# Gates and values of a vision tower: through memory in lots of four tiles instead of copies between partitions

### What is the reference?

```python
z = (u @ W_lin.T + b_lin).transpose(0, 2, 1)
z = conv_general_dilated(z, conv_w, ...)[..., :L] + conv_b[None, :, None]   # 3 taps
xs = [z[:, i * d:(i + 1) * d] for i in range(ORDER)]
v = z[:, ORDER * d:] + u.transpose(0, 2, 1)
...
for i in range(ORDER):
    v = v + softmax(xs[i], axis=1) * _fft_conv(h[i][None], v, Bmat[i])
```

### Which lines change?

Each lot (four tiles for steps 0 to 3, then the pairs 16-17 and 18-19) is written from `stage` to a tensor in device memory, row by row, by one DMA. When that has landed, three DMAs, one for each channel group, read it into `X3`. All of them are issued by SyncE, lot after lot. A staging slot is free again when its lot is written. The last pair still moves by nine direct DMAs (two on SyncE's queue, four on ScalarE's, three on GpSimd's). GpSimd issues no other moves. The warm-up matmuls at the seam go from 3 + 3 + 4 + 2 to 2 + 2 + 2 + 1, and the six spreading blocks on ScalarE are placed elsewhere.

```diff
@@ -113,6 +113,7 @@
         ones_sb = sb("ones_sb", [128, 128])
         scratch = nc.dram_tensor("filter_rows", [ORDERS, D + 1, PITCH], F32, kind="Internal").ap()
 
+        tokens = nc.dram_tensor("token_rows", [SLOTS * POS, GROUPS * (ORDERS + 1) * DG], F32, kind="Internal").ap()
         toep0_sb = sb("toep0_sb", [128, DG * ROWS])
         toep = [toep0_sb[0:ROWS, :].rearrange("p (a b) -> p a b", b=ROWS), sb("toep1_sb", [ROWS, DG, ROWS])]
 
@@ -164,7 +165,7 @@
         warm = coefT[:, :, :].rearrange("p a b -> p (a b)")
 
 
-        WARM_START, WARM_MOVE = 2, (3, 3, 4, 2)
+        WARM_START, WARM_MOVE = 2, (2, 2, 2, 1)
 
 
         warm_ready = sem("warm_ready")
@@ -198,8 +199,10 @@
         gate_ready = sem("gate_ready")
         gate_last = sem("gate_last")
         vtok_ready = sem("vtok_ready")
-        moved = [sem(f"moved{k}") for k in range(4)]
-        moved_pool = [sem(f"moved_pool{k}") for k in range(4)]
+        written = [sem(f"written{p}") for p in range(TILES // 2)]
+        moved = sem("moved")
+        moved_last = sem("moved_last")
+        moved_pool = sem("moved_pool")
         moved_act = sem("moved_act")
         env_exp = sem("env_exp")
         filt_step = sem("filt_step")
@@ -236,7 +239,7 @@
 
 
         BACK = {1: [0], 2: [1], 3: [2, 3]}
-        BLOCKS_AT = {(2 + n // 3, n % 3 * 2): [n] for n in range(ORDERS * GROUPS)}
+        BLOCKS_AT = {(1, 1): [0], (2, 0): [1], (2, 1): [2], (3, 0): [3], (3, 1): [4], (4, 0): [5]}
 
         def back(g, c):
             return [STEPS[g][k] for k in BACK.get(c, []) if 0 <= g and k < len(STEPS[g])]
@@ -274,9 +277,8 @@
                 queue.wait_ge(tok_ready, TILES)
             elif step:
 
-                p = (t - BATCH * (2 if step > SPARE_STEPS[0] else 1)) // 2
-                queue.wait_ge(moved[p % 4], 16 * sum(SP_PARTS[k] for k in range(p % 4, p + 1, 4)))
-                queue.wait_ge(moved_pool[p % 4], 16 * sum(POOL_PARTS[k] for k in range(p % 4, p + 1, 4)))
+                before = t - BATCH * (2 if step > SPARE_STEPS[0] else 1)
+                queue.wait_ge(written[[before in ts for ts in LOTS].index(True)], 16)
 
         def strips(queue, i):
 
@@ -302,24 +304,45 @@
 
 
 
+
         PARTS = [(j, g) for j in range(TILE_IMAGES) for g in range(GROUPS)]
-        POOL_PARTS = {p: 3 for p in range(len(PAIRS))}
-        ACT_PARTS = {len(PAIRS) - 2: 3, len(PAIRS) - 1: 3}
-        SP_PARTS = {p: len(PARTS) - POOL_PARTS.get(p, 0) - ACT_PARTS.get(p, 0) for p in range(len(PAIRS))}
+        LAST = len(PAIRS) - 1
+        LOTS = [ts for ts in STEPS[:-2]] + PAIRS[2 * (len(STEPS) - 2):LAST]
+        SP_LAST, ACT_LAST, POOL_LAST = PARTS[:2], PARTS[2:6], PARTS[6:]
         DVE_SCALES = STEPS[-2][0]
 
-        def move(queue, p, parts, signal):
-
-
-            if 2 * p < DVE_SCALES:
-                queue.wait_ge(gate_ready, 2 * p + 2)
+        def staged_all(queue, last):
+
+            if last < DVE_SCALES:
+                queue.wait_ge(gate_ready, last + 1)
             else:
-                queue.wait_ge(gate_last, 2 * p + 2 - DVE_SCALES)
-            queue.wait_ge(vtok_ready, 2 * p + 2)
-            t0 = 2 * p
-            if TILE_IMAGES * (t0 + 2) > late_slots:
+                queue.wait_ge(gate_last, last + 1 - DVE_SCALES)
+            queue.wait_ge(vtok_ready, last + 1)
+
+        ROW = GROUPS * (ORDERS + 1) * DG
+
+        def write_rows(queue, k):
+            ts = LOTS[k]
+            staged_all(queue, ts[-1])
+            dst = bass.AP(tokens.tensor, ts[0] * ROWS * ROW, [[ROW, ROWS], [ROWS * ROW, len(ts)], [1, ROW]])
+            queue.dma_start(dst, staged(ts[0])[:, 0:len(ts)].rearrange("p t g a d -> p t (g a d)")).then_inc(written[k], 16)
+
+        def read_rows(queue, k):
+            queue.wait_ge(written[k], 16)
+            s0, n = LOTS[k][0] * TILE_IMAGES, len(LOTS[k]) * TILE_IMAGES
+            if s0 + n > late_slots:
 
                 queue.wait_ge(toep_made, ORDERS * GROUPS)
+            for g in range(GROUPS):
+                src = bass.AP(tokens.tensor, s0 * POS * ROW + g * (ORDERS + 1) * DG,
+                              [[ROW, POS], [POS * ROW, n], [1, (ORDERS + 1) * DG]])
+                queue.dma_start(X3[g * POS:(g + 1) * POS, s0:s0 + n].rearrange("p b a d -> p b (a d)"),
+                                src).then_inc(moved, 16)
+
+        def move_last(queue, parts, signal):
+            staged_all(queue, TILES - 1)
+            queue.wait_ge(toep_made, ORDERS * GROUPS)
+            t0 = 2 * LAST
             for j, g in parts:
                 queue.dma_start(
                     X3[g * POS:(g + 1) * POS, TILE_IMAGES * t0 + j:TILE_IMAGES * (t0 + 1) + j + 1:TILE_IMAGES]
@@ -384,8 +407,10 @@
             sp.dma_start(rows[0:1], filt_sb[127:128, 1]).then_inc(filt_saved, 16)
             for i in range(ORDERS):
                 strips(sp, i)
-            for p in range(len(PAIRS)):
-                move(sp, p, PARTS[:SP_PARTS[p]], moved[p % 4])
+            for k in range(len(LOTS)):
+                write_rows(sp, k)
+                read_rows(sp, k)
+            move_last(sp, SP_LAST, moved_last)
             for p in range(len(PAIRS)):
                 added(sp, p)
                 sp.dma_start(out[:, 2 * p:2 * p + 2, :], h[:, 2 * p:2 * p + 2, :]).then_inc(stored, 16)
@@ -433,10 +458,7 @@
                         if g + 3 < len(STEPS) and t == STEPS[g][len(STEPS[g + 3]) - 1]:
                             rsqrt(g + 3, mv_ready, ve_ready, rstd_ready)
                         softmax_scale(t)
-                        if t % 2:
-                            move(pool, t // 2, PARTS[len(PARTS) - POOL_PARTS[t // 2]:], moved_pool[t // 2 % 4])
-            for p in range(DVE_SCALES // 2, len(PAIRS)):
-                move(pool, p, PARTS[len(PARTS) - POOL_PARTS[p]:], moved_pool[p % 4])
+            move_last(pool, POOL_LAST, moved_pool)
             for g in range(len(STEPS)):
                 rsqrt(g, mv2_ready, ve2_ready, rstd2_ready)
 
@@ -521,8 +543,7 @@
                         if t >= AHEAD + 2 * BATCH:
                             load(t)
 
-            for p, n in ACT_PARTS.items():
-                move(act, p, PARTS[SP_PARTS[p]:SP_PARTS[p] + n], moved_act)
+            move_last(act, ACT_LAST, moved_act)
 
             def vT_evac(t):
                 act.wait_ge(vT_ready, t + 1)
@@ -903,14 +924,11 @@
             for k in range(2):
                 pe.wait_ge(gate_last, TILES - DVE_SCALES - 1 + k)
                 warm_up(WARM_MOVE[k + 1])
-            for k in (3, 0, 1, 2):
-                if k == (len(PAIRS) - 1) % 4:
-
-                    warm_up(WARM_MOVE[3])
-                pe.wait_ge(moved[k], 16 * sum(SP_PARTS[p] for p in range(k, len(PAIRS), 4)))
-            for k in range(4):
-                pe.wait_ge(moved_pool[k], 16 * sum(POOL_PARTS[p] for p in range(k, len(PAIRS), 4)))
-            pe.wait_ge(moved_act, 16 * sum(ACT_PARTS.values()))
+            pe.wait_ge(moved, 16 * GROUPS * len(LOTS))
+            warm_up(WARM_MOVE[3])
+            pe.wait_ge(moved_last, 16 * len(SP_LAST))
+            pe.wait_ge(moved_pool, 16 * len(POOL_LAST))
+            pe.wait_ge(moved_act, 16 * len(ACT_LAST))
             n = 0
             for i in range(ORDERS):
                 pe.wait_ge(toep_made, GROUPS * (i + 1))
```

### Where does the old version spend its time?

How to read it: one execution, slowest core, us unless ns; L and a number is a source line. 1 busy time by engine, 2 the same in 40 slices (tenths; PEclk the granted TensorE clock), 3 DMA queues, 4 the chain that set the end, 5 groups by cost and what they waited for, 6 DMA issues and landing times.

```text
span 237.8 us, 3572 instructions
## 1 busy us (share of the span) xinstructions
PE 214.3 (90%) x1190; PEld 165.6 (70%) x1190; DVE 154.6 (65%) x426; ACT 90.2 (38%) x252; POOL 72.6 (31%) x105
## 2 busy tenths in 40 slices
PE   6899799999999999968867999999979999989564
PEld 3799578677677675424444449999958999877453
DVE  4258277667677668566798405666648877895933
ACT  2000323243559596774555100000027568724410
POOL 8220200202693573784675400000002222120900
PEclk9999999999999999997996799999999999999959
DMA  6999557663526112033133410000000000000415
GB/s 205 355 406 405 167 137 205 137 208 68 164 70 177 62 59 93 3 96 95 48 104 113 145 60 0 0 3 0 4 0 0 0 3 0 3 0 1 134 54 155
DMA packets 14602, 23.40 MB, mean 98 GB/s; under 512 B 3076, under 2 KB 10654, under 8 KB 14344
## 3 DMA queue, kind: packets, MB, share of 16 engines
q1 hardware_dynamic: 11196, 17.64, 23.9%
q10 hardware_dynamic: 1692, 3.32, 4.1%
q0 software_dynamic: 1696, 2.22, 3.4%
HBM read 14.93 MB, written 2.15 MB: 72 GB/s over the span
## 4 chain that ended last, share of the span: by engine, by line
PE 71%; DVE 10%; ACT 10%; issue 4%; DMA 3%; SPq 1%; DVEq 0%; ACTq 0%
PE bank L819 15%; PE bank L927 13%; PE bank L850 12%; PE bank L803 5%; PE bank L950 4%; ACT toep_sb L485 4%; DVE toep_sb L576 3%; PE bank L951 3%; PE bank L864 3%; DMA xbuf<-in_xT 3%; PE bank L942 3%; PE bank L831 2%; PE bank L987 2%; PE bank L962 2%; PE bank L961 2%
## 5 line engine op out<-in xcount | busy, mean ns | idle before, releaser
L611 DVE SCALAR_TENSOR_TENSOR zc<-bank,convw_sb,zc 128x432 f32<-128x432 f32 (+3 forms) x30 | 18.8, 628 | 28.4 <-ACT zc L471 28.3
L535 ACT COPY xbuf<-bank 64x120 f32<-64x120 f32 x66 | 16.5, 252 | 49.8 <-PE bank L942 48.6
L407 POOL TENSOR_SCALAR vareps<-mv 120x4 f32<-120x4 f32 (+1 forms) x12 | 2.9, 240 | 101.4 <-DVE mv L592 101.4
L927 PEld LDWEIGHTS bank<-X,toep_sb 120*120 120x120 f32 x256 | 31.3, 184 | 1.1 <-issue 0.5
L927 PE MATMUL bank<-X,toep_sb 120*120 120x128 f32 (+1 forms) x256 | 31.9, 289 | 0.0
L471 ACT ACTIVATE zc<-bank,convw_sb 128x444 f32<-128x444 f32 (+3 forms) x30 | 20.7, 699 | 29.1 <-PE bank L850 29.1
L850 PE MATMUL bank<-uTA,wlinA_sb 128*128 128x444 f32 (+3 forms) x60 | 27.3, 537 | 0.7 <-ACT uTB L454 0.7
L819 PE MATMUL bank<-wproj_sb,xbuf 128*120 128x192 f32 x144 | 26.7, 338 | 0.7 <-DMA xbuf<-in_xT 0.4
L426 POOL TENSOR_SCALAR stage<-stage,rsum 120x192 f32<-120x192 f32 x24 | 18.0, 759 | 29.1 <-DVE rsum L628 29.0
L819 PEld LDWEIGHTS bank<-wproj_sb,xbuf 128*120 128x120 f32 x144 | 24.0, 188 | 3.5 <-issue 1.9
L850 PE MATMUL bank<-uTB,wlinB_sb 128*128 128x444 f32 (+3 forms) x60 | 26.1, 517 | 0.0
(11 more groups left out here) (88 smaller groups left out, 363.9 us busy)
## 6 DMA issues: line engine op xcount, KB each, us to landing
toep_sb<-in_xT SPq DMA_DIRECT2D x10, 360.0 KB, 9.5
xbuf<-in_xT ACTq DMA_DIRECT2D x8, 360.0 KB, 5.0
X<-stage SPq DMA_DIRECT2D x45, 60.0 KB
toep_sb<-filter_rows SPq DMA_DIRECT2D x3, 793.8 KB
X<-filter_rows SPq DMA_DIRECT2D x3, 793.8 KB
out_rows<-h SPq DMA_DIRECT2D x11, 180.0 KB, 2.2
xbuf<-in_xT SPq DMA_DIRECT2D x4, 360.0 KB, 6.8
X<-stage POOLq DMA_DIRECT2D x24, 60.0 KB, 2.4
```

Of the source, the lines that this page charges most:

```text
L535: nc.scalar.copy(dst.rearrange("p (j l) -> p j l", j=TILE_IMAGES), src[:, g]).then_inc(vT_copied, 1)
L611: nc.vector.scalar_tensor_tensor(dst[:, :, 1:SEQ], src[:, :, 0:SEQ - 1], convw_sb[0:m, c, 1:2], dst[:, :, 1:SEQ], ALU.mult, ALU.add).then_ ...
L927: ins = mm(y_block(n)[:, :, j:j + wide], toep[i][:, d, :], X3[:, 0:IMAGES, ORDERS, d:d + wide], start=True, stop=True)
```

### What were the times without the change?

| what | value |
|---|---|
| time, median of 3 runs | 241.58 us (239.83 to 242.77) |
| profiled execution, its own time | 239.72 us |
| span of its profile | 237.8 us |
| TensorE busy | 214.3 us (90%) |
| VectorE / ScalarE / GpSimd busy | 154.6 / 90.2 / 72.6 us |
| DMA, highest of 40 slices | 406 GB/s |
| DMA from 130 to 142 us | share 0.36, 110 GB/s |
| granted TensorE clock, 115 to 130 us / 130 to 142 us / 142 to 175 us | 0.88 / 0.86 / 1.00 |

### Did it help?

The edit cost 8.7% of the run time.

The changed kernel takes 261.43 us (median of 4 runs, 260.86 to 261.77) against 241.95 us before (239.83 to 242.77). It is slower by 19.5 us. The recorded ratio, taken over fast runs, is 1.087 (95% interval 1.082 to 1.092), while the two medians alone divide to 1.081. The profiled execution took 261.14 us, its span is 259.3 us against 237.8 us.

The account below looks back on a forecast made before the run. TensorE was taken to wait between gates and filters, twelve warm-up matmuls setting the filters' start before the change and late transfers after it. The sum was 241.6 + 2.5 - 0.5 = 243.6 us; predicted 243.5 us, range 238 to 249.

Parts of the forecast that it names:

- The pipeline: Steps before the last gate scaling: earlier filter spreading gains, waiting for staging slots costs; net counted as -0.5 us.
- earlier spreading: ScalarE's filter spreading, 2.41 us at 83 us: one block moves into the stretch TensorE bounds, gaining up to 2.4 us.
- one wait of about 2 us for a slot: Staging slots come free only when a whole lot is written; step 2 probably waits 2 us for that.
- The seam: Between gates and long filters, where TensorE waits: serial writes and reads on one queue cost about 2.5 us.
- The chain from the scaling of tile 15 to the last landing: One-queue transfers before the filters: tile 15 scaled at 121.4 us, last reads landing at about 142 to 143.5 us.
- TensorE idling and starting at the lower clock: Before the filters TensorE idles, then begins them at the lower granted clock, worth 1 to 1.5 us more.
- The shorter warm-up: Seven warm-up matmuls instead of twelve before the filters, saving about 4.3 us if data arrive by 138 us; doubted.
- The rival on the faster side: Transfers land in about 3.5 us each, shorter warm-up and spreading count: about 236.5 us; over 2% faster given 0.12.

### Why was the prediction wrong?

The change made the kernel 19.5 us slower (241.95 to 261.43 us); 243.5 us with a range to 249 us had been forecast. The main cause of the loss is that work waits for lots of four to pass through memory, in two places of nearly the same weight. In the pipeline, staging slots come free only when a whole lot of four is written: with the same lots written in two halves and slots freed by halves, the kernel took 247.19 us, 14.2 us less. At the seam, all lots pass one queue as write, landing, reads, next write: with direct copies from tile 12 on, and no other edit, it took 248.37 us, 13.1 us less (one run each). With both edits it took 235.81 us, against 240.92 us for the kernel before beside it, so nothing of the loss is left for a third cause. Making every lot a pair, with no other edit, also gave most of it back: 244.00 us.

Point by point:

- The pipeline, counted as -0.5 us (a gain of up to 2.4 us from earlier spreading, less one wait of about 2 us for a slot): this is the step that failed. The last scaling ended 11.3 us late. The mechanism had been named, but at one step and at 2 us, for which no row was given; there were two waits of 5.2 us on ScalarE, ahead of the first tiles of two steps, and each set the pipeline back by 5.6 us. The lot can only be written when its fourth tile is scaled (69.95 us), and the write takes 6.57 us, while the kernel before had started that exponential at 71.07 us. A write of two tiles, issued at 62 us when they are scaled, is out of the way by then: with the lots written in halves the exponential started at 71.09 us. A gain from the spreading does not show: with the old places and warm-up put back the kernel took 261.56 us, and in its one trace the last scaling even ended 3.2 us earlier.
- The seam, counted as +2.5 us: right in kind, wrong in size; measured +9.6 us. The chain from the scaling of tile 15 to the last landing was put at 21 to 22 us and took 28.4 us. The mis-sized term is the transfers. From the scaling to the first landing and from landing to landing, the forecast has 4.9, 6.7, 5.5 and 3.5 to 5 us; measured were 6.5, 10.4, 6.6 and 4.9 us. About half of the miss is the second: the 540 KB write of tiles 16 and 17 took 9.07 us behind 1080 KB of reads, which had been reckoned at 300 GB/s. The first, a write of 1080 KB, had been reckoned with 406 GB/s, the rate of the loads at the start; it took 6.53 us. (That rate and the 180 KB store give 2.7 and 1.8 us, 4.5 us and not 4.9, so this slip in the sum did not cause the miss.)
- What the seam is made of: another order of writes and reads on the queue, same lots, shortened it from 18.19 to 15.18 us; lots of two, in the old order, to 13.48 us; direct copies to 6.03 us. So neither the order nor the size of a lot alone explains it; going through memory at the end does. A second queue for the reads was not tried, and how much of the rest is bytes and how much landing stays open.
- TensorE idling and starting at the lower clock, counted as 1 to 1.5 us: about right, with 1.6 us. After 12.89 us of idling, at a granted clock of 0.50 (the lower level, 1.2 GHz) over the last 4.8 us before it started again, its last warm-up pair took 2.08 us for 1.04 at full clock, and the stretch from the first filter matmul to the end grew by 0.6 us.
- The shorter warm-up, 4.3 us if the data were there by 138 us: the data were not there. With both waits removed they were there at 138.6 us, and the seam shrank from 8.60 to 6.08 us: the warm-up run took 8.05 us instead of 12.02 us, and TensorE then idled for 1.29 us until the data came.
- The rival on the faster side, transfers of 3.5 us each: a pair's write alone does take 3.6 us, as the kernel with lots of two shows; but the lots that held the slots were of four, and the writes at the seam stood behind reads.

The Trainium skill, "DMA: Bandwidth & Descriptors", section "Queues, rings and completion order", says that each DMA engine takes the descriptors of a ring in order. The traces fit that: 3.6 us for a 540 KB write on a free queue, 9.07 us behind 1080 KB of reads.

The Trainium skill, "DMA: Bandwidth & Descriptors", section "Anatomy of one DMA — SWDGE (gpsimd) path", gives 2.0 us plus the bytes at 436 GB/s for a DMA issued from GpSimd. For the 1,105,920 bytes of a lot that would be 4.5 us, an estimate from that page of the Trainium skill; the writes here were issued by SyncE and took 6.53 to 6.57 us, so its figures do not carry over to them.

### What carries over to other kernels?

Larger lots save transfers but tie things together: the buffers of a lot come free only when its last member is done and the whole has landed, so look at who needs the first slot next, and when (here 1 us after the last member was ready, against a write of 6.6 us). Free buffers by the smallest unit that the next user needs, even if the readers take larger ones. Where an engine waits at the end of a stage, count every serial landing there with the measured time of a transfer of the same direction and size, and take the detour through memory only where nobody waits for it.

### What did the runs show of the hardware that was not expected?

Writes from on-chip memory to device memory ran well below the rate of the loads. With lots of two, a write of 540 KB (552,960 bytes) was seen to land 3.6 us after its issue, five times within 0.1 us; one of 1080 KB takes 6.55 us. The difference, 2.9 us for 552,960 bytes, is about 190 GB/s, with 0.7 us on top; the loads at the start reached 406 GB/s in a slice. The line through these two sizes is no rule for others: it gives 1.7 us for the 180 KB stores of the output, which take 2.2 us. So a rate read from loads is no price for stores with rows of 2304 bytes over 120 partitions. Whether it is the direction, the rows, the number of partitions or the number of transfers under way was not separated.

A write behind reads on the same queue grew with what stood ahead of it. The 540 KB write took 3.6 us alone, 5.1 to 6.1 us when issued right behind 540 KB of reads, and 9.07 to 9.50 us right behind 1080 KB, over the changed kernel and those with halved writes, lots of two and another order. Whether the order on the queue does this or only the sharing of the DMA engines is open, as reads on a second queue were not tried.
